# A radix search on one NeuronCore: five-way rounds in place of four-way, and four instructions moved inside the first loop

**Profile.** The page is one execution under the profiler, slowest core; times in us unless marked ns, Lnnn a source line. Parts: engine busy times, 40 slices in busy tenths (PEclk is TensorE's granted clock), DMA queues, the critical chain, the costliest instruction groups (busy, mean ns, idle before and its releaser), DMA issues.

```text
span 1310.0 us, 40627 instructions
## 1 busy us (share of the span) xinstructions
PE 1130.9 (86%) x13284; PEld 1061.8 (81%) x13284; DVE 981.3 (75%) x3134; ACT 767.2 (59%) x2274; POOL 784.3 (60%) x886
## 2 busy tenths in 40 slices
PE   2589999999999999999741116999999999999998
PEld 2579899999999999999631115999999999999998
DVE  3467677877777777778758896887788888778884
ACT  2366677776777677776614313555555555555554
POOL 3466666666666666675100007777777777777774
PEclk9799999999999999999955557999999999999999
DMA  8657566667676767662000004555555555555553
GB/s 173 149 136 173 145 167 159 165 153 178 147 166 154 176 156 170 157 164 69 24 14 0 0 0 134 169 166 170 169 171 169 169 167 168 166 170 170 169 167 114
DMA packets 159224, 183.44 MB, mean 140 GB/s; under 512 B 28522, under 2 KB 140660, under 8 KB 159188
## 3 DMA queue, kind: packets, MB, share of 16 engines
q1 hardware_dynamic: 134612, 107.46, 34.3%
q0 software_dynamic: 24576, 75.52, 19.5%
HBM read 158.93 MB, written 14.35 MB: 132 GB/s over the span
## 4 chain that ended last, share of the span: by engine, by line
issue 16%; POOL 15%; DMA 9%; DVE 7%; PE 3%; POOLq 0%; DVEq 0%; ACT 0%
POOL arena L541 15%; DMA arena<-ffn_table,index 9%; DVE arena L973 2%; DVE index L1106 2%; PE ps L1318 1%; PE ps L1304 0%; PE ps L1255 0%; DVE arena L1050 0%; DVE arena L1042 0%; DVE bound L991 0%; DVE kept L982 0%; PE ps L1407 0%; DVE arena L1045 0%; DVE arena L962 0%; DVE arena L1047 0%
## 5 line engine op out<-in xcount | busy, mean ns | idle before, releaser
L541 POOL DMA_INDIRECT arena<-ffn_table,index x384 | 389.1, 1013 | 247.2 <-DVE index L1106 142.4
L1186 PE MATMUL ps<-wtok_h,work 128*98 128x192 f16 x1024 | 259.8, 254 | 30.6 <-POOL work L494 18.7
L1188 PE MATMUL ps<-wtok_h,work 128*98 128x192 f16 x1024 | 257.1, 251 | 0.0
L1187 PE MATMUL ps<-wtok_l,work 128*98 128x192 f16 x1024 | 257.0, 251 | 0.0
L494 POOL TENSOR_TENSOR work<-arena,work 128x1568 f16<-128x1568 f32 x64 | 203.5, 3180 | 39.2 <-ACT work L576 39.2
L725 ACT ACTIVATE work<-ps 128x392 f16<-128x392 f32 x192 | 95.4, 497 | 198.4 <-PE ps L1212 133.6
L1407 PE MATMUL ps<-arena,work 128*98 128x192 f16 x768 | 189.7, 247 | 1.8 <-DVE work L1128 1.0
L1409 PE MATMUL ps<-arena,work 128*98 128x192 f16 x768 | 188.9, 246 | 0.0
L1408 PE MATMUL ps<-arena,work 128*98 128x192 f16 x768 | 188.9, 246 | 0.0
L1186 PEld LDWEIGHTS ps<-wtok_h,work 128*98 128x98 f16 x1024 | 131.0, 128 | 32.3 <-issue 21.6
L717 ACT ACTIVATE work<-ps 128x768 f16<-128x768 f16 x192 | 148.5, 808 | 13.0 <-PE ps L1380 8.5
(11 more groups left out here) (222 smaller groups left out, 3532.0 us busy)
## 6 DMA issues: line engine op xcount, KB each, us to landing
arena<-in_x_dram SPq DMA_DIRECT2D x384, 196.0 KB, 3.7
resid<-fresh SPq DMA_DIRECT2D x64, 147.0 KB
out_dram<-fresh SPq DMA_DIRECT2D x64, 147.0 KB
arena<-ffn_table,index POOLq DMA_INDIRECT x384
ffn_table<-tab_rows SPq DMA_DIRECT2D x32, 144.0 KB, 3.6
wm_in<-in_L_ffn_w_mfc_dram SPq DMA_DIRECT2D x32, 72.0 KB, 3.0
wf_a<-in_L_ffn_w_proj_dram SPq DMA_DIRECT2D x32, 48.0 KB, 2.7
wf_b<-in_L_ffn_w_proj_dram SPq DMA_DIRECT2D x32, 24.0 KB, 2.5
```

Source lines behind the costliest of these rows:

```text
L541: pool.indirect_dma_start(gathered[g][:, s, :], None, table, bass.IndirectOffsetOnAxis(index[g % 2][:, s:s + 1], 0)).then_inc(rows_in[g], 16)
L1186: nc.tensor.matmul(o, x_h[0:KX, p, j // 2, half, j % 2], wtok_h[0:KX, j, :], start=(j == 0), stop=False)
L1187: nc.tensor.matmul(o, x_h[0:KX, p, j // 2, half, j % 2], wtok_l[0:KX, j, :], start=False, stop=False)
L1188: last = nc.tensor.matmul(o, x_l[0:KX, p, j // 2, half, j % 2], wtok_h[0:KX, j, :], start=False, stop=(j == JH - 1))
```

**Old kernel.**

| What | Before |
|---|---|
| time, median of 3 runs (lowest to highest) | 1313.45 us (1310.2 to 1314.53) |
| profiled execution: its time, and its span in the trace | 1311.97 us, 1310.0 us |
| busy over the span | PE 1130.9, PEld 1061.8, DVE 981.3, POOL 784.3, ACT 767.2 us |
| PE busy from 200 to 400 us (first loop) | 197.13 of 200 us, granted clock 0.99 |
| stretch from 680 to 764 us (both searches) | DVE 72.27, ACT 32.40, PE 10.36 us of 84, granted clock 0.50 |
| PE busy from 800 to 1310 us (feed-forward) | 499.28 of 510 us, granted clock 0.99 |

**Reference program.**

```python
def topk_mask(ck, k):                      # ck: (64, 3072), k = 768
    probs = softmax(ck)
    _, idx = top_k(probs, k)
    return zeros_like(probs).at[rows, idx].set(1.0)

h = layernorm(patches(x) @ w_proj + b_proj) * gamma + beta
h = h + attention(layernorm(h))
z = layernorm(h)
ck = relu(z.mean(axis=1) @ w1.T) @ w2.T    # router scores
h = h + (relu(z @ w_mfc.T) * topk_mask(ck, 768)) @ w_ffn.T
```

**Change tried.** TRIALS goes from 3 to 4 and ROUNDS from 8 to 7; each round picks one of five intervals, so the step sizes are powers of five. DVE still counts two trials, ACT now counts two, each into a signs row of its own. The loops over rounds are written out on DVE, ACT and PE. In the first loop POOL runs `low_x` before `affine`, ACT `normalise_h1` before `attention_roots`, DVE `keep_pooled` after `attention_products` and `low_hnT`, and PE `transpose_tab` after `embed` and `project`.

```diff
-    TRIALS = 3
-    ROUNDS = 8
+    TRIALS = 4
+    ROUNDS = 7
+    COUNTED = TRIALS // 2
-        signs = tied.bitcast(F16)[:, 0:FH]
+        signs = [tied.bitcast(F16)[:, k * FH:(k + 1) * FH] for k in range(2)]
-                size = 4.0 ** (ROUNDS - 1 - r)
+                size = float((TRIALS + 1) ** (ROUNDS - 1 - r))
# POOL, step1
+                if on(0):
+                    low_x(n, p)
                 if on(3):
                     affine(n - 3)
-                if on(0):
-                    low_x(n, p)
# ACT, step1
+                if on(4):
+                    normalise_h1(n - 4, n - 1)
                 if on(6):
                     attention_roots(n - 6)
-                if on(4):
-                    normalise_h1(n - 4, n - 1)
# ACT, search
-            def count_third(r, starts):
+            def count_signs(r, starts):
                 act.wait_ge(trial_ready, r + starts)
-                nc.scalar.activation(signs, key, ACT.Sign, bias=trials[:, TRIALS - 1:TRIALS], scale=-1.0,
-                                     accum_out=counts[:, TRIALS - 1:TRIALS]).then_inc(count_act, 1)
-            with act.Fori(0, ROUNDS) as r:
-                count_third(r, 1)
+                for t in range(COUNTED, TRIALS):
+                    last = nc.scalar.activation(signs[t - COUNTED], key, ACT.Sign, bias=trials[:, t:t + 1], scale=-1.0,
+                                                accum_out=counts[:, t:t + 1])
+                last.then_inc(count_act, 1)
+            for r in range(ROUNDS):
+                count_signs(r, 1)
# DVE, step1
-                if on(8):
-                    keep_pooled(n - 8)
                 if on(5):
                     attention_products(n - 5, 1 - p)
                 if on(4):
                     low_hnT(n - 4)
+                if on(8):
+                    keep_pooled(n - 8)
# DVE, search
-                for t in range(TRIALS - 1):
+                for t in range(COUNTED):
-            with dve.Fori(0, ROUNDS // 4) as four:
-                for k in range(4):
-                    search_round(4 * four + k, 4 * four + k, 1)
+            for r in range(ROUNDS):
+                search_round(r, r, 1)
# PE, step1
                 if on(0):
                     embed(n, p, 0)
-                if p == 1 and on(0):
-                    transpose_tab(i)
                 if on(8):
                     pool_tokens(n - 8, p)
                 if on(0):
                     embed(n, p, 1)
                 if on(6):
                     project(n - 6, p)
+                if p == 1 and on(0):
+                    transpose_tab(i)
                 if on(4):
                     qkv(n - 4)
# PE, search
-            with pe.Fori(ROUNDS, 2 * ROUNDS) as r:
+            for r in range(ROUNDS, 2 * ROUNDS):
                 total(r)
```

More of the change, by code:

```diff
@@ L691, in _ @@
             act.wait_ge(count_act, ROUNDS)
-            nc.scalar.activation(signs, dist, ACT.Exp, scale=-1.0, accum_out=exp_sum[:, :]).then_inc(exp_sum_ready, 1)
+            nc.scalar.activation(signs[0], dist, ACT.Exp, scale=-1.0, accum_out=exp_sum[:, :]).then_inc(exp_sum_ready, 1)
             act.wait_ge(exp_sum_ready, 1)
-            with act.Fori(ROUNDS, 2 * ROUNDS) as r:
-                count_third(r, 2)
+            for r in range(ROUNDS, 2 * ROUNDS):
+                count_signs(r, 2)
             act.wait_ge(denominator_ready, 1)
@@ L751, in _ @@
             nc.vector.memset(squares[:, :, :], 1.0)
[L753 to L756, removed]
+            nc.vector.memset(limits[:, 0:COUNTED], K - 0.5)
+            nc.vector.memset(limits[:, COUNTED:TRIALS], 2 * K - F - 0.5)
+            nc.vector.memset(weights[:, 0:COUNTED], 1.0)
+            nc.vector.memset(weights[:, COUNTED:TRIALS], 2.0).then_inc(fills_set, 1)
             def apart():
@@ L978, in search_round @@
                 nc.vector.tensor_scalar(
-                    next_trials[:, :], offsets[:, bass.ds(turn + 1, 1), :].rearrange("p r t -> p (r t)"),
+                    next_trials[:, :], offsets[:, turn + 1, :],
                     bound[:, :], None, ALU.add).then_inc(next_ready, 1)
@@ L986, in search_round @@
                 dve.wait_ge(next_ready, r + 1)
-                size = step_size[:, bass.ds(turn, 1)]
+                size = step_size[:, turn:turn + 1]
                 nc.vector.scalar_tensor_tensor(out=trials[:, :], in0=size.to_broadcast([P, TRIALS]),
@@ L1018, in _ @@
             start_search()
-            with dve.Fori(0, ROUNDS // 4) as four:
-                for k in range(4):
-                    search_round(ROUNDS + 4 * four + k, 4 * four + k, 2)
+            for r in range(ROUNDS):
+                search_round(ROUNDS + r, r, 2)
             dve.wait_ge(bound_ready, 2 * ROUNDS + 2)
@@ L1319, in total @@
                                  stop=True).then_inc(total_done, 1)
-            total(0)
-            with pe.Fori(1, ROUNDS) as r:
+            for r in range(ROUNDS):
                 total(r)
```

**After the run.** The edit saved 1.5% of the run time.

| | Before | Changed |
|---|---|---|
| time, median (lowest to highest) | 1313.99 us (1310.2 to 1315.37) | 1293.57 us (1291.02 to 1295.83) |
| ratio, 95% interval | | 0.9849 (0.982 to 0.9877) |
| profiled execution: span in the trace | 1310.0 us | 1293.7 us |

What follows compares the result with a forecast made beforehand. It took DVE's chain to bound the searches and PE the first loop; 1313.45 us less 10 for the search and 9 for the first loop gave about 1294 us, between 1285 and 1306.

Steps and rivals of the forecast that it cites:

- The search: In the searches: two rounds fewer at an unchanged 4.80 us save 9.6 us; with the loops written out, about 10 us.
- ACT's second count: In a search round: it should end near 732.1, just ahead of DVE's counts (732.31), so the period stays 4.80 us.
- writing out the loops: In the searches: it takes away a few jumps, about half a microsecond.
- The wait for the chunk: In the first loop: PE stands 18.5 us for the table chunk; moving the transposes later gains 9 us of it.
- The other moves: In the first loop: moving `keep_pooled` and `normalise_h1` shortens chains that PE does not wait for; counted as nothing.
- POOL's order: In the first loop: `affine` comes after a `low_x` of 3.17 us; DVE reading its result a step later should cover it.
- The way to the other side: First loop: DVE's normalisation holds PE back 0.5 us in 64 steps, 32 us, about 1335 us; slower by over 0.3%: 0.07.

**Why the prediction was right, and where it was right for the wrong reason.**

**The main cause.** The kernel gained 20.4 us from two independent things. First, the searches need 14 rounds instead of 16: with the new search alone the kernel took 1301.23 us against 1312.31. Second, PE no longer waits for the weight chunk in the first loop: with `transpose_tab` moved alone it took 1284.86 us against 1312.31. Together these two took 1276.21 us against 1314.13, or 37.9 us less. The moves on POOL, ACT and DVE gave 17.5 us of that back, 11.4 of them in the loop's last steps: the drain takes 61.8 us in the changed kernel and 50.4 us with the search and `transpose_tab` alone.

**The search: right, a little too small.** I took two rounds of 4.80 us and half a microsecond for the loops, 10 us together. It was 11.5 us by the traces. ACT's second count ended 0.32 us ahead of DVE's, as I had forecast. The term that was too small is writing out the loops: done alone it shortened the rounds to 4.70 us and the whole stretch by 2.0 us. The other 9.5 us are the two rounds.

**The wait for the chunk: the mechanism right, the size far too small.** I read 18.5 us of PE's waits and counted 9 us as gained. The stretch from the first to the last embedding shrank by 26.3 us with this move alone, and the wait fell only from 18.5 to 5.8 us. So the wait rows carried about half, and the 9 us were the term of the sum that was far off.

Of the 18.5 us, 11.6 lay in three waits before 105 us and 6.9 in nineteen behind that. With the move the latter are gone, and the 27 pairs of steps behind the first pooling matmul took 484.7 us instead of 502.0: the loss was 17.3 us where the rows had 6.9. It is the waiting and not the old place that costs: with the moves on POOL, ACT and DVE alone, where the transposes stand at the old place and mostly don't wait, such a pair lasted 18.01 us, against 17.95 with `transpose_tab` moved. Three things come on top of the rows. First, in the steady part two steps lasted 18.38 us from transpose to transpose (246.21 to 264.59) before and 17.95 us after, a loss of 0.43 us where the row in front of the transpose showed a wait of 0.15. Second, the start of the loop had long waits (one of 5.3 us) that I had written off in part; with the move they shrank by 5.8 us, and the first pooling matmul came 8.6 us earlier (105.36 to 96.72). Third, PE's clock: the windows view (columns: window, length, busy time with count of PE, PEld, DVE, ACT and POOL, granted clock, DMA share, GB/s) of the kernel before,

```profile
140.00:340.00 200.00, 196.86 (x2036) 183.86 (x2034) 152.40 (x613) 143.95 (x557) 132.28 (x151) 1.00 0.66 159
340.00:360.00 20.00, 20.00 (x194) 18.85 (x193) 14.29 (x57) 12.78 (x49) 11.96 (x14) 0.91 0.63 150
```

and of the changed one:

```profile
340.00:360.00 20.00, 20.00 (x216) 18.95 (x214) 15.11 (x64) 14.48 (x57) 13.68 (x15) 1.00 0.66 165
```

PE had stood 0.77 us for the chunk before 339.00. In the 20 us from 340 on the granted clock was 0.91 on average (1.00 is 2.4 GHz), and PE did 194 matmuls in that time instead of 216; from 341 to 344 us the granted clock was 0.51, the lower of its two levels (1.2 GHz), and before and behind that 1.00. Another such stretch lay between 120 and 140 us (0.91), behind a wait of 1.73 us for the chunk before 134.04. By the distances of the pooling matmuls those two pairs of steps lasted 21.60 and 20.64 us instead of 18.4, together 5.4 us, in which those waits of 1.73 and 0.77 us are contained. The Trainium skill, "TensorE: Matmul & The Clock Gate", part 1, says that the clock is gated by how busy PE is, and the trace agrees: no such stretch is left where PE doesn't wait. In the changed kernel PE was busy 499.79 of the 500 us from 100 to 600, at a granted clock of 1.00. But not every wait brought such a stretch: with the moves on POOL, ACT and DVE alone PE stood 1.59 us before 95.38 and 0.75 us before 131.51, and the clock was 1.00 from 90 to 140 us. Which wait does it stays open.

**The other moves: wrong.** I counted nothing for `keep_pooled` and `normalise_h1`, since PE does not wait for those chains and the moves shorten them. But `keep_pooled` was moved later, and PE does wait for it: the projection may write its bank only when the pooled sums have been copied out. The waits view of the kernel before, 20 to 660 us, had the row:

```profile
PE ps L1243 <- DVE pooled_b L856: 3.8, 5, 1.6
```

As long as an embedding is there to run, the wait is hidden. In the last steps there is none, and the projection stood 14.0 us for `keep_pooled` in the changed kernel; the drain, which is the time from the last embedding to the sum over images, took 61.8 us instead of 48.8. Most of these 13.0 us are not waits, though: in the drain PE was busy 44.53 us for 263 matmuls at a granted clock of 0.67, before 34.90 us for 260 at 0.87. With `keep_pooled` put back at its old place alone, the drain took 53.4 us and the kernel was 28.2 us below the one before instead of 20.4. The moves on POOL, ACT and DVE also lengthened the start by some 4 us (577.6 us of embeddings against 573.8 with the search and `transpose_tab` alone), as told below. So the 9 us that I had put down for the first loop came out as 22.8 us gained and 13.0 lost: the sum was right because two errors met, which was luck.

**POOL's order: right in the steady part, not at the start.** I had said that the later `affine` would be covered, because DVE reads its result a step later. PE was busy 200.00 of 200 us in the steady part, so it was. The way to the other side, DVE's normalisation holding PE back in every step, did not come, but it came once, in the loop's first steps. The timeline of the changed kernel:

```profile
51.66 3.69 DVE L793 SCALAR_TENSOR_TENSOR ln<-mv,ln 98x6 f32<-98x6 f32 x1
...
52.21 3.12 POOL L495 TENSOR_TENSOR work<-arena,work 128x1568 f16<-128x1568 f32 x1
...
56.27 0.36 PE L1187 MATMUL ps<-wtok_h,work 128*98 128x192 f16 x1 [6.58 <-DVE z L802]
```

A small DVE operation on the way to the normalised image fell on POOL's `affine` and `low_x` and ended with the latter; PE stood 6.58 us for that image, where it had stood 2.70 before and 2.28 with the search and `transpose_tab` alone, in which this operation took 0.17 us. With `keep_pooled` put back it stood 6.62 us all the same. The pieces that were moved on ACT and DVE only begin to change places some steps later, so this is POOL's move, though it was not run alone.

**What I got wrong on the way.** I then thought that the three moves on POOL, ACT and DVE do nothing for the steady part, and expected about 1327 us of them alone. They took 1308.76 us against 1312.31, because they also bring the chunk earlier: 2.6 us between its last issue and its transpose instead of 2.13, which cut the waits from 18.5 to 5.5 us. Either these or PE's move free the steady part, and the second one then finds little left to gain. Which of the three brings the chunk earlier stays open.

**What to carry to other kernels.**

A small wait that returns in every turn of a loop that is otherwise full costs more than its row says: measure the distance between the same instruction in successive turns with and without it, and look at the granted clock behind it. Before moving a piece within a software-pipelined step, look at the loop's last steps as well as its steady part: what an embedding hides there is bare in the drain, and here 13 us were lost in 8 steps, 9.6 of them because PE's matmuls ran at a lower clock. When several moves are made together, try each alone: here one of four was enough, and the kernel without the other three was 17.5 us faster.

**What the runs showed of the hardware that I had not expected.**

A DVE `SCALAR_TENSOR_TENSOR` with both tensor inputs in SBUF is held up by a POOL operation that runs beside it. The groups view, 60 to 590 us, first of the kernel before:

```profile
L827 DVE SCALAR_TENSOR_TENSOR yT_a<-vq,coef,k 128x196 f32<-128x196 f32 x55 | 60.5, 1100 | 4.5 <-DVE coef L822 0.2
```

and of the changed kernel:

```profile
L830 DVE SCALAR_TENSOR_TENSOR yT_a<-vq,coef,k 128x196 f32<-128x196 f32 x57 | 24.1, 423 | 4.7 <-DVE coef L825 0.2
```

The same product takes 1.10 us where it falls on `affine`'s first operation (POOL from 315.15 to 316.15, the product from 315.17 to 316.38) and 0.42 us where POOL is idle. At the start of the changed kernel one on 98x6 elements took 3.69 us, beside 0.17 us where POOL was idle, and ended with POOL's `low_x` (at 55.35 and 55.33 us). The Trainium skill, "GPSIMD Engine Reference", section "Key points", says that POOL shares its SBUF interfaces with DVE and contends with DVE instructions that have two SBUF inputs; the traces agree. In the steady part it cost nothing, since PE did not wait for DVE there; at the start it held PE up once, by about 4 us (6.58 us of standing against 2.28).

Addressing small operands of DVE by a register in place of a constant cost 0.10 us in each round of a chain of dependent operations (4.80 against 4.70 us): between two dependent ones the distance was 0.31 us with a register and 0.20 with a constant.
